# Causal attention: score chunks for the row maxima as four matmuls of 32 stationary columns instead of one of 128

## The chip, the cores and the metric

One core of one Trainium2 chip. The metric is the device time of one execution in microseconds. Before the change it was 1384.7 us, the median of 3 runs (1381.62 to 1389.24).

## What is computed

A block of a transformer with two sublayers, each behind a layer norm that is scaled and shifted by modulation rows. The first, in which the change lies, is causal attention with rotary embedding:

```python
h = _layernorm(x, axis=-1) * (1 + ca) + sa            # x: (4, 1024, 256)
q = rope(heads(h @ W_q.T + b_q))                       # 16 heads of 16
k = rope(heads(h @ W_k.T + b_k))
v = heads(h @ W_v.T + b_v)
scores = jnp.einsum('bhtd,bhsd->bhts', q, k)
mask = jnp.where(causal, 0.0, -jnp.inf)
probs = jax.nn.softmax((scores + mask) / jnp.sqrt(jnp.float32(dh)), axis=-1)
out = jnp.einsum('bhts,bhsd->bhtd', probs, v)
x = x + ga * (out.transpose(0, 2, 1, 3).reshape(b, t, d) @ W_o.T + b_o)
```

The second is an attention over the batch axis, a layer norm, eight experts with a limited capacity (their two weight matrices have no nonlinearity between them, so that their product can be formed beforehand) and a last layer norm.

## The kernel before

The program runs in four parts: `prepare` (line 60: modulation rows, first statistics), `attention` (the causal attention; the change is here), `batch_attention` (line 1101) and `experts` (line 1587). In the trace `attention` lasts until some 905 us.

Attention works in four rounds, one for each of the four batches, on heads in four groups (G = 4) of four heads (J = 4). Queries and keys are split into bf16 parts that are stacked on partitions, 6 x 16 = 96 rows (SROWS), so that one bf16 matmul gives a score of nearly fp32 precision. Each group of heads is scored twice:

- First for the maxima of the rows. A score chunk (`score_chunk`, the matmul on line 645) takes 128 queries of one head as stationary operand, 96 rows by 128 columns, and 128, 256, 384 or 512 keys as moving operand, and writes to one of two PSUM banks (`bank_ps`). VectorE takes the maximum of each row (`chunk_maximum`: line 949 with the causal mask for the chunk on the diagonal, line 953 without). There are 12 chunks for a head (`CHUNK`), 48 for a group, 768 in all. A bank is given to the next chunk but one when VectorE has read it (`bank_empty`). These two banks serve the projections for the next batch too (`project`, lines 614, 623, 630).
- Then for the exponentials. `scores_for_exp` (lines 667 and 669) gives scores transposed, keys on partitions, with the negative maxima as three more rows (99 rows); on the diagonal a mask of 128 columns is added by a matmul of its own (line 667). ScalarE takes the exponential from PSUM to `pt` (line 855). `weigh_values` (line 685) multiplies by the values: for each of four heads a stationary operand of 128 x 17 (16 values and a column of ones), moving `pt` in fp32, output at partitions 32 j of one bank `o_ps`. An fp32 matmul appears as two records.

A group of heads takes 12 steps (`STEP`), the first four and the last four of which cross the diagonal: their moving part is 512, 384, 256 or 128 columns for the scores and half of it for each of the two parts of the values. While group g is in its second pass, the chunks of group g + 1 run in between. The order on TensorE is written out in `one_round`: for each place (group and step) a chunk, scores for two heads, a chunk, scores for two heads, a chunk, the first part of the values of the step before, a chunk, the second part, and then what is left of the place's chunks. `chunks_at` says which chunks belong to a place, most often four. In the first group projections stand at the head of places. After the last group come nine places (`PIECES`), a transpose of the output or a product with W_o (lines 696, 704, 710), with two chunks behind each but the first; they belong to the next round. The last round has no projections and no chunks in its last group or pieces.

Ahead of the first round, the expert weights' products are formed on TensorE (`fold`: line 598, fp32, 256 columns, and line 601, fp32, 1 column, both 128 stationary columns). The first 64 chunks alternate with them, a chunk and then a piece of the fold. At the end of it ScalarE takes the folded bias (line 884), TensorE transposes it (line 774), VectorE adds to it, ScalarE sends it to memory (line 886) and waits for that transfer before it begins its first round.

Of the kernel before, what the change touches and what calls it, by code (L numbers as in the profile page):

```python
# [19 lines left out]
P = 128  # L20
# [21 lines left out]
SROWS = len(Q_PART) * DH  # L42
# [110 lines left out]

SLOTS = 4
CHUNKS = J * 12
STEPS = 12
PT_BUFS = 3

# [18 lines left out]
PIECES = 9  # L177
PLACES = [(g, s) for g in range(G) for s in range(STEPS)] + [(G, i) for i in range(PIECES)]

# [4 lines left out]
for _n in range(TRANSPOSES, PROJECT):  # L184
    PROJECT_AT[divmod(8 + _n - TRANSPOSES, STEPS)] = (_n,)


def at(place, first, every=2):

    s, rest = divmod(place[0] * STEPS + place[1] - first, every)  # L190
    return s if rest == 0 and 0 <= s < SLOTS and place[0] < G else None


EARLY = 2 * (PIECES - 1)
EARLY_STEP = STEPS - EARLY // 4


def chunks_at(place, last):
# [8 lines left out]
    if g == 0 and s < EARLY_STEP:  # L207
        rest, steps = CHUNKS - EARLY, EARLY_STEP - 1
        return [(1, ch) for ch in range(EARLY + rest * max(s - 1, 0) // steps, EARLY + rest * s // steps)]
# [16 lines left out]
FIRST_TURNS = {("project", n): n for n in range(PROJECT)}  # L226
FIRST_TURNS.update({(G, ch): PROJECT + ch for ch in range(CHUNKS)})
FIRST_TURNS.update({(G + 1, ch): PROJECT + CHUNKS + ch for ch in range(EARLY)})
MISC_TURNS = 20
# [11 lines left out]
def attention(nc, ins, hold):  # L241
# [4 lines left out]
    with ExitStack() as ctx:  # L246
# [16 lines left out]
        part = sb("part", [P, SLOTS, 3, T], BF16)  # L263
# [3 lines left out]
        qs = [sb(f"qs{n}", [P, J, T], BF16) for n in range(G)]  # L267
        ks = [sb(f"ks{n}", [P, J, T], BF16) for n in range(G)]
# [17 lines left out]
        bank_ps = ps("bank_ps", [P, 2, HALF])  # L286
# [13 lines left out]
        bank_for_act, bank_for_dve = sem("bank_for_act"), sem("bank_for_dve")  # L300
# [49 lines left out]
        def bank_empty(eng, r, use):  # L350

            turn = r.turns[use]
            eng.wait_ge(bank_read[turn % 2], r.bank_count(turn) + FREE)
# [233 lines left out]
        def _(pe):  # L587
            pe.wait_ge(w_in, 16 * 11)
            pe.wait_ge(o_zero, 1)

            def fold(e, m, f):

                n = EXPERT_BUF[e]
                if (m, f) == (0, 0):
                    pe.wait_ge(fold_in[n], 32 * EXPERT_BUF[:e + 1].count(n))
                    if e >= 2:
                        pe.wait_ge(w12_read, e - 1)
                product = nc.tensor.matmul(w12_ps[e % 2][:, m, :], w1[n][:, f, m * P:(m + 1) * P], w2[n][:, f, :],
                                           start=(f == 0), stop=(f == FC - 1))
                column = e * KC + m  # L600
                bias = nc.tensor.matmul(o_ps[:, column:column + 1], w2[n][:, f, m * P:(m + 1) * P],
                                        b1[:, e * FC + f:e * FC + f + 1], start=(f == 0), stop=(f == FC - 1))
                if (m, f) == (KC - 1, FC - 1):
                    product.then_inc(w12_full, 1)
                    bias.then_inc(fold_free, 1)
# [29 lines left out]
            def score_chunk(r, chunk):  # L635

                g, ch = chunk[0] % G, chunk[1]
                qt, k0, keys, _ = CHUNK[ch % len(CHUNK)]
                j = ch // len(CHUNK)
                if ch == 0:  # L640
                    pe.wait_ge(unit_in[g], r.batch(UNIT, UNIT + SENT) if chunk[0] < G else r.following(UNIT, UNIT + SENT))
                    if g == G - 1:
                        pe.sem_inc(scratch_free, 1)
                bank_empty(pe, r, chunk)
                nc.tensor.matmul(bank_ps[:, r.turns[chunk] % 2, 0:keys], qs[g][0:SROWS, j, qt * P:(qt + 1) * P],  # L645
                                 ks[g][0:SROWS, j, k0:k0 + keys], start=True, stop=True).then_inc(bank_for_dve, 1)

            def misc_empty(r, turn):
                pe.wait_ge(misc_read, r.misc_count(turn) + FREE)
# [1 line left out]
            def transpose_maxima(r, g):  # L651
                misc_empty(r, misc_turn("maxima", g))

                pe.wait_ge(m_ready, r.batch(G, g + 1 + FREE) if g else r.following(G, 1 + FREE))
                nc.tensor.transpose(misc_ps[0:J * NT, 0:P], negm[:], ident[:]).then_inc(misc_full, 1)

            def scores_for_exp(b, g, s, h):
# [4 lines left out]

                pe.wait_ge(exp_done, 2 * STEPS * G * b + (2 * STEPS * g + 2 * s + h - 1 + 2 * FREE))
                for i in range(2):
# [10 lines left out]
            def weigh_values(b, g, s, part):  # L675

                qh, kb, off, _ = STEP[s]
                pe.wait_ge(exp_done, 2 * STEPS * G * b + (2 * STEPS * g + 2 * s + 2 + 2 * FREE))
                if kb == 0 and part == 0:
# [35 lines left out]
            def one_round(r):  # L715
                b = r.b
                for place in PLACES:
# [6 lines left out]
                    def next_chunk():  # L724

                        for chunk in chunks:
                            score_chunk(r, chunk)
                            break
# [25 lines left out]
                    for chunk in chunks:  # L754
                        score_chunk(r, chunk)

            r = Round(0, first=True)
# [5 lines left out]
            for e in range(4):  # L763
                for piece in pieces:
                    fold(e, *piece)

            for i in range(CHUNKS + EARLY):
                if i == CHUNKS:
                    transpose_maxima(r, 0)
                score_chunk(r, (G, i) if i < CHUNKS else (G + 1, i - CHUNKS))  # L770
                fold(4 + i // len(pieces), *pieces[i % len(pieces)])
# [121 lines left out]
        def _(dve):  # L893
# [49 lines left out]
            def chunk_maximum(r, chunk):  # L943
                turn, ch = r.turns[chunk], chunk[1]
                qt, _, keys, diagonal = CHUNK[ch % len(CHUNK)]
                row = ch // len(CHUNK) * NT + qt
                c.wait(bank_for_dve)
                if diagonal:
                    ins = nc.vector.tensor_tensor_reduce(  # L949
                        out=junk[:, turn % 2, 0:keys], in0=bank_ps[:, turn % 2, 0:keys], in1=tri[:, HALF - keys:HALF],  # L950
                        scale=1.0, scalar=LOWEST, op0=ALU.add, op1=ALU.max, accum_out=mp[:, row, 0:1])
                else:
                    ins = nc.vector.tensor_reduce(mp[:, row, 1:2], bank_ps[:, turn % 2, 0:keys], AX.X, ALU.max)  # L953
                ins.then_inc(bank_read[turn % 2], 1)
# [1023 lines left out]
```

## Time and profile before

| | |
|---|---|
| median of 3 runs | 1384.7 us |
| profiled execution, its own time | 1380.85 us |
| span from first to last instruction | 1379.1 us |
| mean granted TensorE clock | 0.886 |
| matmul records on TensorE | 7,856 |
| score chunks, line 645 | 768 matmuls, mean 341 ns |
| scores for the exponentials, line 669 | 768 matmuls, mean 329 ns |
| mask of the diagonal, line 667 | 512 matmuls, mean 224 ns |
| values, line 685 | 3,072 records, mean 337 ns |
| exponential, line 855 on ScalarE | 384, mean 809 ns |
| maxima on VectorE, line 949 / line 953 | 488 ns / 690 ns mean |

PE is TensorE's matmul side, PEld its weight loads, which can overlap matmuls; DVE is VectorE, ACT is ScalarE, POOL is GpSimd, SP the engine that issues most transfers. A matmul's duration runs from its start to its modelled end, through the array, so matmuls that follow each other overlap in the records; the distance from start to start says how fast they go. 96\*128 in a row means 96 rows and 128 stationary columns. Busy time counts overlapping records once.

### The profile page before, as it was taken

To read this page: it belongs to the slowest core of one execution; us is meant where nothing else is said; L and a number is where in the kernel's file an instruction comes from. 1 tells how busy PE (TensorE), PEld (TensorE's weight loads), DVE (VectorE), ACT (ScalarE), POOL (GpSimd) and SP (SyncE) were. 2 spreads that over 40 slices of the span, in tenths; PEclk is the share of its full clock that TensorE was granted. 3 is DMA by queue.
4 is the path that set the end of the run, shared out by engine and by line. 5 is a ranking of instruction groups with operands and counts; after the bars stand their busy time and mean duration, and the time that the engine had idled before them with its cause. 6 is when DMAs were issued, how large, how long until landed. Compare 5 with 4: busy or idle time off the path is not lost. (4 is left out here: it accounts for less than half of the span.)

```text
span 1379.1 us, 20692 instructions
## 1 busy us (share of the span) xinstructions
PE 1050.1 (76%) x7856; PEld 597.6 (43%) x7856; DVE 788.5 (57%) x2238; ACT 564.5 (41%) x1017; POOL 334.0 (24%) x194
## 2 busy tenths in 40 slices
PE   2696969989889899799899889935998898702700
PEld 0385834434433444434344434423566665602600
DVE  2382745686665777665767688114566654520277
ACT  0220034456344555254564355712665554401122
POOL 1341001750104620216600110012011000048174
PEclk7798989999999999999999999976999999755955
DMA  4939791029270067150174500016012100072544
GB/s 141 322 138 263 147 129 32 1 95 109 30 141 2 1 139 93 54 91 1 70 110 54 91 23 3 2 57 201 16 30 91 49 1 0 1 151 96 179 116 122
DMA packets 95363, 117.01 MB, mean 85 GB/s; under 512 B 11727, under 2 KB 73000, under 8 KB 95137
## 3 DMA queue, kind: packets, MB, share of 16 engines
q1 hardware_dynamic: 85760, 103.32, 34.0%
q0 software_dynamic: 3072, 6.07, 1.5%
q10 hardware_dynamic: 6432, 6.30, 1.5%
q8 instruction: 62, 1.02, 0.4%
q14 instruction: 37, 0.30, 0.1%
HBM read 81.92 MB, written 35.68 MB: 85 GB/s over the span
## 5 line engine op out<-in xcount | busy, mean ns | idle before, releaser
L855 ACT ACTIVATE pt<-st_ps 128x1024 f32<-128x1024 f32 (+3 forms) x384 | 294.8, 809 | 246.5 <-PE st_ps L669 237.7
L949 DVE CUSTOM_DVE_ANT_0 junk<-bank_ps,tri 128x128 bf16<-128x128 f32 (+3 forms) x512 | 246.8, 488 | 141.1 <-PE bank_ps L645 131.0
L645 PE MATMUL bank_ps<-ks,qs 96*128 96x512 bf16 (+3 forms) x768 | 256.6, 341 | 51.2 <-DVE mp L953 25.3
L953 DVE TENSOR_REDUCE mp<-bank_ps 128x1 f32<-128x512 f32 x256 | 176.6, 690 | 82.8 <-PE bank_ps L645 74.9
L669 PE MATMUL st_ps<-qs,ks 99*128 99x512 bf16 (+3 forms) x768 | 201.0, 329 | 0.9 <-ACT pt L855 0.7
L685 PE MATMUL o_ps<-pt,vp 128*17 128x256 f32 (+3 forms) x3072 | 193.6, 337 | 0.1
L645 PEld LDWEIGHTS bank_ps<-ks,qs 96*128 96x128 bf16 x768 | 80.9, 105 | 197.7 <-issue 64.6
L667 PE MATMUL st_ps<-after,ident 128*128 128x128 bf16 x512 | 103.7, 224 | 12.9 <-ACT pt L855 11.7
L669 PEld LDWEIGHTS st_ps<-qs,ks 99*128 99x128 bf16 x768 | 74.9, 100 | 41.2 <-ACT pt L855 2.6
L685 PEld LDWEIGHTS o_ps<-pt,vp 128*17 128x17 f32 x3072 | 54.4, 96 | 82.1 <-issue 48.1
L667 PEld LDWEIGHTS st_ps<-after,ident 128*128 128x128 bf16 x512 | 50.2, 100 | 36.3 <-ACT pt L855 20.8
L623 PE MATMUL bank_ps<-ht,wqk 128*128 128x512 f32 x128 | 61.0, 608 | 2.0 <-DVE mp L953 2.0
L1240 PE MATMUL b_a_ps<-b_h_t,b_w_in 128*128 128x512 f32 x128 | 60.7, 619 | 1.6 <-ACT b_q L1360 0.9
L1448 POOL TENSOR_TENSOR b_hb<-b_h,b_bias_out 128x1024 f32<-128x1024 f32 x8 | 18.8, 2355 | 172.9 <-DVE y_all L1531 135.5
L556 POOL TENSOR_TENSOR xn<-xn,sw 128x512 f32<-128x512 f32 x16 | 20.3, 1266 | 166.5 <-DVEq L993 166.5
L1742 POOL DMA_INDIRECT slots_in<-y_all,e_to_i x32 | 31.4, 980 | 97.1 <-DVEq L1821 87.7
L504 POOL TENSOR_TENSOR sw<-qk,sin 128x1024 f32<-128x1024 f32 x16 | 37.6, 2353 | 68.7 <-ACT qk L811 61.7
L1384 ACT ACTIVATE b_pr<-b_s_ps,b_negm 128x128 f32<-128x128 f32 x128 | 45.2, 367 | 17.8 <-DVE b_negm L1515 17.6
L1835 DVE TENSOR_TENSOR e_res<-e_p_ps,held_b_sb 128x512 f32<-128x512 f32 x16 | 11.1, 692 | 72.1 <-PE e_p_ps L1679 72.1
L811 ACT ACTIVATE qk<-bank_ps,bqk 128x512 f32<-128x512 f32 x32 | 22.0, 687 | 70.4 <-PE bank_ps L623 70.4
L1670 PE MATMUL e_t_ps<-held_ident,e_rows 128*128 128x128 f32 x64 | 9.9, 311 | 52.5 <-DMA e_rows<-slots_in 52.5
L545 POOL COPY vp<-xb 128x2048 f32<-128x2048 f32 x4 | 7.6, 1890 | 169.8 <-ACTq L863 169.8
(211 smaller groups left out, 1758.6 us busy)
## 6 DMA issues: line engine op xcount, KB each, us to landing
qk_scratch<-part SPq DMA_DIRECT2D x16, 768.0 KB, 3.8
qs<-qk_scratch SPq DMA_DIRECT2D x96, 128.0 KB, 9.5
ks<-qk_scratch SPq DMA_DIRECT2D x96, 128.0 KB, 9.8
xn<-in_x SPq DMA_DIRECT2D x6, 1024.0 KB, 6.5
pt<-in_w_t SPq DMA_DIRECT2D x5, 1024.0 KB, 14.6
xb<-in_x SPq DMA_DIRECT2D x4, 1024.0 KB, 10.2
x<-xn SPq DMA_DIRECT2D x4, 1024.0 KB, 5.4
b_x<-x SPq DMA_DIRECT2D x32, 128.0 KB, 2.9
```

The source lines that it names most:

```text
L504: nc.gpsimd.tensor_tensor(sw[:, s % 2, :], qk[:, s, :], sin[:], ALU.mult).then_inc(t2_ready, 1)
L623: last = nc.tensor.matmul(bank, wqk[:, k, s * P:(s + 1) * P], ht[:, k, half * HALF:(half + 1) * HALF], start=(k == 0), stop=(k == KC - 1))
L645: nc.tensor.matmul(bank_ps[:, r.turns[chunk] % 2, 0:keys], qs[g][0:SROWS, j, qt * P:(qt + 1) * P], ks[g][0:SROWS, j, k0:k0 + keys], start= ...
L667: nc.tensor.matmul(st_ps[:, h, i, off:off + P], ident16[:], after16[:], start=True, stop=False, skip_group_check=True)
L669: last = nc.tensor.matmul(st_ps[:, h, i, off:HALF], ks[g][0:SROWS + MROWS, j, kb * P:(kb + 1) * P], qs[g][0:SROWS + MROWS, j, qh * HALF + ...
L685: last = nc.tensor.matmul(o_ps[32 * j:32 * j + DH + 1, lo:hi], vp[:, kb, J * g + j, :], pt[:, s % PT_BUFS, j, lo:hi], start=(kb == 0 and p ...
L855: nc.scalar.activation(pt[:, s % PT_BUFS, 2 * h:2 * h + 2, off:HALF], st_ps[:, h, :, off:HALF], ACT.Exp, scale=DH ** -0.5).then_inc(exp_do ...
L949: ins = nc.vector.tensor_tensor_reduce(out=junk[:, turn % 2, 0:keys], in0=bank_ps[:, turn % 2, 0:keys], in1=tri[:, HALF - keys:HALF], scal ...
L953: ins = nc.vector.tensor_reduce(mp[:, row, 1:2], bank_ps[:, turn % 2, 0:keys], AX.X, ALU.max)
L1240: last = nc.tensor.matmul(a_ps[:, m, :], w_in[:, k, first:first + P], h_t[:, k, :], start=(k == 0), stop=(k == KC - 1))
L1384: nc.scalar.activation(pr[k % 3][:, a, :], s_ps[:, a // 2, (a % 2) * P:(a % 2 + 1) * P], ACT.Exp, bias=negm[k % 2][:, a:a + 1], accum_out= ...
L1742: nc.gpsimd.indirect_dma_start(out=slots_in, out_offset=bass.IndirectOffsetOnAxis(ap=to_i[:, t:t + 1], axis=0), in_=y_all[:, t, :], in_off ...
```

## The change

In `score_chunk` the one matmul of 128 stationary columns becomes four of 32 columns each, with the same moving operand; piece i writes to partitions 32 i to 32 i + 31 of the same bank. The wait stands ahead of the first, the signal to VectorE behind the last. The scores for the exponentials stay at full width.

```diff
+COLUMNS = 32
...
+            def in_columns(out, lhs_t, rhs, start, stop):
+
+                for i in range(P // COLUMNS):
+                    part = slice(COLUMNS * i, COLUMNS * (i + 1))
+                    last = nc.tensor.matmul(out[part], lhs_t[:, part], rhs, start=start, stop=stop, skip_group_check=True)
+                return last
...
                 bank_empty(pe, r, chunk)
-                nc.tensor.matmul(bank_ps[:, r.turns[chunk] % 2, 0:keys], qs[g][0:SROWS, j, qt * P:(qt + 1) * P],
-                                 ks[g][0:SROWS, j, k0:k0 + keys], start=True, stop=True).then_inc(bank_for_dve, 1)
+                in_columns(bank_ps[:, r.turns[chunk] % 2, 0:keys], qs[g][0:SROWS, j, qt * P:(qt + 1) * P],
+                           ks[g][0:SROWS, j, k0:k0 + keys], True, True).then_inc(bank_for_dve, 1)
```

## Rows read from the trace of the kernel before

**Rows 1.** The page, busy time by engine

```profile
PE 1050.1 (76%) x7856; PEld 597.6 (43%) x7856; DVE 788.5 (57%) x2238; ACT 564.5 (41%) x1017; POOL 334.0 (24%) x194
```

**Rows 2.** Busy time by stretch, with granted clock, DMA share and GB/s last

```profile
121.00:181.00 60.00, 50.93 (x322) 45.40 (x322) 36.62 (x115) 2.57 (x5) 0.00 (x0) 0.90 0.87 201
181.00:905.00 724.00, 640.24 (x5602) 293.92 (x5603) 464.13 (x1387) 367.57 (x493) 176.22 (x83) 0.96 0.34 59
869.00:879.00 10.00, 9.07 (x144) 5.20 (x141) 0.68 (x2) 7.23 (x13) 0.00 (x0) 1.00 0.02 3
```

**Rows 3.** Waits of PE, 181 to 905 us: total us, times, longest

```profile
PE bank_ps L645 <- DVE mp L953: 25.3, 26, 3.5
...
PE misc_ps L710 <- DVEq L992: 10.6, 9, 1.4
PE bank_ps L645 <- DVE mp L949: 7.2, 14, 1.3
```

**Rows 4.** Waits, 112 to 182 us

```profile
PE st_ps L598 <- DMA pt<-in_w: 6.0, 1, 6.0
```

**Rows 5.** Timeline of ACT, 180 to 191.5 us: start, duration, idle before

```profile
190.36 1.94 ACT L855 ACTIVATE pt<-st_ps 128x1024 f32<-128x1024 f32 x2 [7.13 <-DMA b<-b_sb]
```

**Rows 6.** Timeline of PE, 500 to 512 us

```profile
501.62 0.31 PE L685 MATMUL o_ps<-pt,vp 128*17 128x64 f32 x8
501.86 0.39 PE L645 MATMUL bank_ps<-ks,qs 96*128 96x512 bf16 x1
...
503.89 0.63 PE L685 MATMUL o_ps<-pt,vp 128*17 128x256 f32 x8
504.45 0.39 PE L645 MATMUL bank_ps<-ks,qs 96*128 96x512 bf16 x1
504.77 0.63 PE L685 MATMUL o_ps<-pt,vp 128*17 128x256 f32 x8
505.33 0.39 PE L645 MATMUL bank_ps<-ks,qs 96*128 96x512 bf16 x1
505.56 0.60 PE L669 MATMUL st_ps<-qs,ks 99*128 99x512 bf16 x2
```

**Rows 7.** Groups by form, 181 to 905 us: busy us, mean ns, idle before

```profile
L953 DVE TENSOR_REDUCE mp<-bank_ps 128x1 f32<-128x512 f32 x236 | 162.8, 690 | 76.6 <-PE bank_ps L645 69.0 <-DVE xb L937 2.2 <-DVE sw L990 1.4
...
L685 PE MATMUL o_ps<-pt,vp 128*17 128x256 f32 x1536 | 120.2, 392 | 0.0
...
L685 PEld LDWEIGHTS o_ps<-pt,vp 128*17 128x17 f32 x3072 | 54.4, 96 | 82.1 <-issue 48.1 <-ACT pt L855 24.8
```

**Rows 8.** Timeline of PEld, 500 to 512 us

```profile
504.77 0.13 PEld L685 LDWEIGHTS o_ps<-pt,vp 128*17 128x17 f32 x8 [0.23 <-issue]
505.33 0.10 PEld L645 LDWEIGHTS bank_ps<-ks,qs 96*128 96x128 bf16 x1 [0.42 <-issue]
505.34 0.32 PEld L669 LDWEIGHTS st_ps<-qs,ks 99*128 99x128 bf16 x2
```

**Rows 9.** Timeline of PEld, 14.5 to 16.3 us

```profile
15.18 0.09 PEld L101 LDWEIGHTS p_rows_ps<-p_wmod,p_silu 128*4 128x4 f32 x1 [0.34 <-issue]
16.12 0.30 PEld L106 LDWEIGHTS p_cols_ps<-p_silu,p_wmod 128*128 128x128 f32 x2 [0.86 <-issue]
```

**Rows 10.** Timeline of PE, 133.5 to 135.6 us

```profile
133.91 0.22 PE L645 MATMUL bank_ps<-ks,qs 96*128 96x128 bf16 x1
133.97 0.65 PE L598 MATMUL st_ps<-pt 128*128 128x256 f32 x2
134.45 0.28 PE L601 MATMUL o_ps<-b,pt 128*128 128x1 f32 x2
134.59 0.38 PE L645 MATMUL bank_ps<-ks,qs 96*128 96x512 bf16 x1
134.81 0.60 PE L598 MATMUL st_ps<-pt 128*128 128x256 f32 x2
135.24 0.28 PE L601 MATMUL o_ps<-b,pt 128*128 128x1 f32 x2
```

## The prediction

> **What bounds the kernel now.** I read the busy shares first [rows 1], then the same by stage [rows 2]. The stage from 181 to 905 us is the causal attention's four rounds: TensorE is busy for 640 of 724 us at a granted clock of 0.96 (near its upper level of 2.4 GHz), VectorE for 464, ScalarE for 368. So TensorE sets the pace there, and what it waits for is small: the waits of its matmuls for the maxima's banks sum to 25.3 + 7.2 us, those for the bank of a round's last products to 10.6 [rows 3]. Before it, from 121 to 181, TensorE is busy for 51 of 60 us with expert products between score chunks; its wait for a weight transfer is one of 6 us [rows 4], ahead of the stretch in which chunks and products alternate. Its end is on the path: ScalarE sends the folded bias out then, and waits 7.13 us for it to land before the first exponential at 190.36 [rows 5]. A later end moves all that follows.
>
> The reader should then see what lies between two matmuls. In an ordinary step TensorE runs chunk, scores, chunk, scores, chunk, values, chunk, values [rows 6]. The values' matmuls have 17 stationary columns each and write at partitions 0, 32, 64, 96: they are column tiles already. Eight of them, four heads in two fp32 passes, last 392 ns each by the mean [rows 7], yet the next line starts 0.56 us after the first, so four run at a time. That is the evidence that four tiles of 32 columns will run side by side too, and that the change doesn't quadruple the streaming.
>
> **What a change of geometry costs.** A full-width chunk of 512 keys is followed by full-width scores after 0.23 us (505.33 to 505.56), and one of 128 keys hands on to a full-width product after 0.06 [rows 10], so 0.22 of the 0.23 is streaming. The same chunk is followed by tiled values after 0.32 (504.45 to 504.77): **0.10 us to go in**. Eight tiled matmuls of 256 columns are followed by a full-width chunk after 0.56, where two passes stream 0.44; eight of 64 columns after 0.24 where two passes stream 0.12 [rows 6]: **0.12 us to come out**, of which I give 0.02 to the staggered starts of the four tiles. The weight loads say why: in full width the scores' load starts 0.01 us after the chunk's matmul did, under it; across a change the load waits for the whole stream plus 0.1 (504.77, 505.33) [rows 8]. That it is the geometry and not the number format shows at the start, fp32 on both sides: 512 fp32 columns stream in 0.43 to 0.44; the last load of 4 stationary columns starts at 15.18, with the matmul before its own, so two streams or 0.86 remain; the full-width load starts at 16.12, 0.94 later [rows 9]; while fp32 and bf16, both full width, follow each other without a loss (133.91 to 133.97) [rows 10].
>
> The Trainium skill, TensorEngine Tiling (Array Packing), Key Properties, says that a change of tiling mode, not of tile, drains the engine. By that rule, the trace agrees. The values' eight loads are done 0.13 us after the first began, though each lasts 0.096 [rows 7, 8]: the loads of four tiles overlap too, and the sum has no term for them. The same page (Feature Incompatibilities) says that column tiling excludes the fast weight load, which speaks against this change: if four loads of 32 columns ran bare and in turn, an estimate from 32 columns at 1.2 GHz (TensorE: Matmul & The Clock Gate, LDWEIGHTS) is 0.1 us a chunk, and the sum would be some 40 us higher.
>
> **The change, part by part.** The arithmetic, the banks, VectorE's work and all waits are what they were; each chunk's wait stands before its first piece and its signal behind its last. Added are 3 x 768 = 2,304 matmuls and as many loads. What costs is where geometry changes. I counted by walking the order that the code writes (three rounds with projections, one last round, from the first place to the last):
> - before: 650 changes, all at the values' lines; after: 881.
> - removed, 538: 298 from chunk to values, 240 from values to chunk.
> - added going in, 415: 324 from scores to chunk, 91 from projections, transposes or output products to chunk.
> - added coming out, 354: 320 from chunk to scores, 34 from chunk to fp32 lines of full width.
>
> In an ordinary step four go and four come, so it is even; the excess comes from steps without values beside them (the first of a group), from chunks beside projections, and from the pieces at a round's end.
> Added: 415 x 0.10 = 41.5; 354 x 0.12 = 42.5; the 34 fp32 loads, now bare, 0.05 each (two products after a 128-key chunk take 0.48 instead of 0.43 [rows 10]) = 1.7. Removed: 538 x 0.10 = 53.8. A hand-over inside tiled mode has no row of its own; between 0 and 0.02, the stagger; I take 0.01, 5.4. Together 85.7 - 53.8 + 5.4 = **+37.3 us** of TensorE's time in the rounds.
> Hidden of that: the bank waits of 32.5 us come in 40 places [rows 3]; most stand at a chunk behind scores, where up to four added changes (0.43) lie between the chunk whose bank is awaited and this one. 40 x 0.2 = 8 us, half of the most. At the rounds' ends 48 changes lie beside waits of 10.6 us; 5 us of them vanish. Rounds: 37.3 - 13 = **+24**. Neither cover goes away; if VectorE becomes late next, it is where values with 64 columns stand between chunks (0.24 us today, 0.1 less after), since its pass over 512 keys takes 0.69 [rows 7].
> The expert stage: 64 chunks stand between a 1-column fp32 product and a 256-column one, both full width. Going in is free or nearly so: the two 1-column products and the chunk's start lie 0.14 apart (134.45 to 134.59), and stream plus 0.10 fits in it; at most 0.10. Coming out costs 0.12 plus 0.05 for the bare fp32 load. 64 x 0.17 = **+11**, at most 17. VectorE doesn't cover it: 37 us busy of 60 [rows 2]. The transfers don't either, since the wait lies ahead of the stretch [rows 4]; if I am wrong in this, it takes at most its 6 us off.
> Sum: +35 us. On the profiled execution's 1380.85 us that is 1416; the median of the runs is 3.9 above it, so 1384.7 + 35 = **1420 us**.
>
> Bounds of this case: nothing hidden, 0.02 for a hand-over, 0.10 more for each expert chunk: 37.3 + 5.4 + 17 = +60, 1445. All 43.1 us of waits swallow their full length: 37.3 - 43.1 + 11 = +5, 1390.
>
> **Rivals.**
> 1. *The waits take it all* (chance 0.08): 1390, no change that can be measured. For: VectorE's bank waits are as large as the net. Against: they sit in 26 + 14 places, the changes in 769.
> 2. *A change between bf16 tiles and bf16 full width is free* (0.06), the side on which it ends faster: every drain in the rows has fp32 tiles on one side. Place: chunk to scores and back, 644 of the 769. Left are the stagger (320 x 0.02 = 6), the 91 and 34 changes beside fp32 lines (9 + 6), the experts' 11, and the removed 48.4: -16, 1369. It decides where such a change costs under about 0.03 us. Against it: bf16 full width beside an fp32 tile pays just what fp32 beside fp32 pays, and a drain should ask for nothing but the geometry.
> 3. *Chunk and values drain between them although both are tiled* (0.04), by the format: the removed 48.4 don't come back, 1384.7 + 83 = 1468.
> 4. *The four pieces don't overlap as the values do*, say at half rate for bf16 (0.03), or the change isn't tiles at all. All chunks hold 294,912 columns, 123 us of streaming at 0.213 us for 512: half rate adds 123 us, 1540; one after another three times that. Against: the values' rows.
> 5. *The matmuls can't be fed so fast* (0.04). The stage has 5,602 matmul records in 724 us and will have 7,714, one in 97 ns; its densest 10 us ran one in 69 [rows 2]. Only the shortest steps on the diagonal, with 40 matmuls then, ask for more; two in each of 15 groups that have chunks, up to 1 us each, are 0 to 30 us, up to 1450. The Trainium skill, TensorE: Matmul & The Clock Gate (Wait — 56ns, not 53.3ns?), gives about 62 ns for a MATMUL where the sequencer's microcode decodes it; that estimate puts the limit just under those 69.
>
> **How the numbers follow.** Forecast 0.75. 0.5%, 7 us, is about what a measurement of this kernel can tell from no change. Faster: rival 2 and 0.01 of 1, 0.07. Same: the rest of rival 1 and the lowest edge of the forecast, 0.08. Slower: 0.85. The range 1396 to 1446 holds the forecast but its edges (0.72), rival 5 for the most part and a little of rival 1, near 0.8.
>
> **What the next profile would show.** Chunk lines as x4 of 96*32, starts a few ns apart, mean still near 390 ns for 512 keys: if near 700, rival 4. Scores' loads after a chunk 0.33 us behind it, not under it: if they still start beside it, rival 2. Between a chunk and values no gap, 0.22 to 0.23: if 0.32, rival 3. The expert stage 10 to 17 us longer, each round 5 to 9 us longer, TensorE's bank waits smaller. The forecast is wrong if the attention's rounds don't grow, or grow by over 50 us.

## The result: 1457.4 us, slower by 5%, and outside the range

The changed kernel takes 1457.38 us, the median of 4 runs (1452.57 to 1468.62), beside 1386.69 us for the kernel before on the same chip. The ratio is 1.0526 (95% interval 1.0454 to 1.0598); in a later series of its own it was 1.0605 (1.0577 to 1.0633). The direction was forecast. The size, +71 and later +83 us instead of +35, was not, and it lies above the range. The profiled execution took 1452.57 us with a span of 1450.8, 71.7 more than before.

### The profile after

The page, first busy time by engine, then the granted clock in 40 slices of some 36 us, the instruction queue, and the score chunks' group:

```profile
PE 1124.1 (77%) x10160; PEld 640.2 (44%) x10160; DVE 787.5 (54%) x2238; ACT 568.6 (39%) x1017; POOL 334.3 (23%) x194
...
PEclk7796555999999999989999999995899999855955
...
q8 instruction: 80, 1.31, 0.4%
...
L596 PE MATMUL bank_ps<-ks,qs 96*32 96x512 bf16 (+3 forms) x3072 | 275.5, 353 | 47.6 <-DVE mp L961 26.7
```

Of this group, the pieces over 512 keys in the four rounds (246.7 to 992.6 us):

```profile
L596 PE MATMUL bank_ps<-ks,qs 96*32 96x512 bf16 x1412 | 142.3, 393 | 23.8 <-DVE mp L961 22.2 <-DVE mp L957 1.4
```

The same lines of the kernel before:

```profile
PEclk7798989999999999999999999976999999755955
...
q8 instruction: 62, 1.02, 0.4%
```

TensorE has exactly the 2,304 records more that were counted, and 74 us more of busy time than in [rows 1]. The four pieces of a chunk run side by side: 1,412 pieces over 512 keys, of 393 ns each, take 142.3 us of busy time, which is what 353 chunks took before (139.1 us, 396 ns each). What was not forecast stands in the clock row: from the fourth slice on, four slices read 6 5 5 5 where before there was 8 9 8 9.

The stages, cut at the first product of the expert stage (127.9 and 128.6 us), at the first matmul of the first round (181.1 and 246.7) and at the last output product of the fourth (915.8 and 992.6). The last three columns are the granted clock, the DMA share and GB/s; before first, then after:

```profile
127.90:181.10 53.20, 50.64 (x321) 45.30 (x321) 36.38 (x113) 2.57 (x5) 0.00 (x0) 0.95 0.84 181
...
181.10:915.80 734.70, 648.52 (x5631) 299.78 (x5631) 466.13 (x1389) 367.57 (x493) 180.01 (x86) 0.96 0.34 58
```

```profile
128.60:246.70 118.10, 116.42 (x510) 82.60 (x510) 37.18 (x113) 2.57 (x5) 0.00 (x0) 0.50 0.41 84
...
246.70:992.60 745.90, 661.01 (x7742) 308.45 (x7743) 463.62 (x1389) 371.30 (x493) 180.49 (x86) 0.96 0.33 57
```

The expert stage's alternation went from 53.2 to 118.1 us, +64.9. The four rounds together, for which +24 was forecast, went from 734.7 to 745.9, +11.2. Before the alternation lie +0.7 us, behind the rounds -5.1; together 71.7. So the loss is where the sum had put +11, and the clock beside it is 0.50, TensorE's lower level of 1.2 GHz, for all of the stretch, where it was 0.95 before.

How that looks one chunk at a time (timeline of PE in the changed kernel; start, duration):

```profile
128.63 1.22 PE L606 MATMUL st_ps<-pt 128*128 128x256 f32 x2 [6.43 <-DMA pt<-in_w]
...
133.52 0.62 PE L596 MATMUL bank_ps<-ks,qs 96*32 96x512 bf16 x4
134.07 1.22 PE L606 MATMUL st_ps<-pt 128*128 128x256 f32 x2
135.09 0.43 PE L609 MATMUL o_ps<-b,pt 128*128 128x1 f32 x2
135.44 0.62 PE L596 MATMUL bank_ps<-ks,qs 96*32 96x512 bf16 x4
```

From one chunk of 512 keys to the next it takes 1.92 us. In the kernel before, once its clock had gone up, a chunk of 512 keys and its products took 0.78, from this line to the chunk at 133.91 [rows 10]:

```profile
133.13 0.38 PE L645 MATMUL bank_ps<-ks,qs 96*128 96x512 bf16 x1
```

Both kernels wait some 6 us for keys and again some 6 us for weights just ahead, and by the trace's records of the granted clock both fall to the lower level at 119 us. The kernel before is back at the upper one at 132.8 us, five microseconds after its first product. The changed one stays down until 259.4, past the end of the stage. The Trainium skill (TensorE: Matmul & The Clock Gate, Part 1: The HAM clock gate) says that the low clock is the default and that activity on TensorE releases it; the fall in the two waits and the return at 132.8 in the kernel before agree, but from 128.6 to 246.7 us here TensorE was busy by its records almost without a gap, 116.42 of 118.10 us in the row above, and the clock was not released.

### The profile page after: what moved, and what is told of

It reads as the page before. It is cut to its first block and busy times, and to the rows that moved or that the text cites. A ratio compares the mean times of both kernels' runs of the same rounds, so it can differ in the third digit from the quotient of the medians.

```text
span 1450.8 us, 25300 instructions
## 1 busy us (share of the span) xinstructions
PE 1124.1 (77%) x10160; PEld 640.2 (44%) x10160; DVE 787.5 (54%) x2238; ACT 568.6 (39%) x1017; POOL 334.3 (23%) x194
## 5 line engine op out<-in xcount | busy, mean ns | idle before, releaser
L596 PE MATMUL bank_ps<-ks,qs 96*32 96x512 bf16 (+3 forms) x3072 | 275.5, 353 | 47.6 <-DVE mp L961 26.7
L677 PE MATMUL st_ps<-qs,ks 99*128 99x512 bf16 (+3 forms) x768 | 205.0, 332 | 0.9 <-ACT pt L863 0.7
L693 PE MATMUL o_ps<-pt,vp 128*17 128x256 f32 (+3 forms) x3072 | 185.9, 331 | 4.9 <-issue 4.9
L596 PEld LDWEIGHTS bank_ps<-ks,qs 96*32 96x32 bf16 x3072 | 78.9, 95 | 215.8 <-issue 82.4
L693 PEld LDWEIGHTS o_ps<-pt,vp 128*17 128x17 f32 x3072 | 81.4, 99 | 52.7 <-issue 14.6
L677 PEld LDWEIGHTS st_ps<-qs,ks 99*128 99x128 bf16 x768 | 65.8, 99 | 39.5 <-issue 15.7
L675 PEld LDWEIGHTS st_ps<-after,ident 128*128 128x128 bf16 x512 | 45.3, 99 | 51.2 <-issue 22.9
L800 ACT ACTIVATE o_sb<-st_ps 128x512 f32<-128x512 f32 x8 | 4.8, 595 | 147.3 <-PE st_ps L606 131.7
L606 PE MATMUL st_ps<-pt 128*128 128x256 f32 x96 | 49.5, 616 | 6.4 <-DMA pt<-in_w 6.4
```

The lines of the kernel that those rows point to most:

```text
L596: last = nc.tensor.matmul(out[part], lhs_t[:, part], rhs, start=start, stop=stop, skip_group_check=True)
L675: nc.tensor.matmul(st_ps[:, h, i, off:off + P], ident16[:], after16[:], start=True, stop=False, skip_group_check=True)
L677: last = nc.tensor.matmul(st_ps[:, h, i, off:HALF], ks[g][0:SROWS + MROWS, j, kb * P:(kb + 1) * P], qs[g][0:SROWS + MROWS, j, qh * HALF + ...
L693: last = nc.tensor.matmul(o_ps[32 * j:32 * j + DH + 1, lo:hi], vp[:, kb, J * g + j, :], pt[:, s % PT_BUFS, j, lo:hi], start=(kb == 0 and p ...
```

## The experiments

### One part of the change at a time

`e1_rounds_only` leaves the expert stage's chunks at full width, `e2_experts_only` the rounds', `e3_scores_too` goes on from the first: in the rounds the scores for the exponentials and the masks are given out in pieces too, so that chunk, scores and values have one geometry.

```diff
 # e1: only the rounds (e2 the other way round: if r.first)
+                give_out = in_columns if not r.first else nc.tensor.matmul
-                in_columns(bank_ps[:, r.turns[chunk] % 2, 0:keys], ...
+                give_out(bank_ps[:, r.turns[chunk] % 2, 0:keys], ...
 # e3: e1, and
-                        nc.tensor.matmul(st_ps[:, h, i, off:off + P], ident16[:], after16[:],
-                                         start=True, stop=False, skip_group_check=True)
-                    last = nc.tensor.matmul(st_ps[:, h, i, off:HALF], ...
+                        in_columns(st_ps[:, h, i, off:off + P], ident16[:], after16[:], True, False)
+                    last = in_columns(st_ps[:, h, i, off:HALF], ...
```

What was expected of `e1_rounds_only`:

> The 64 chunks in the expert stage go back to full width, those of the rounds stay in four pieces. Theory A (TensorE's clock never comes back in the expert stage, and that is most of the loss): the stage runs at the upper level again, as before from about 133 us on, the first round starts near 181 us, and 5 to 20 us over the kernel before remain, 1392 to 1407. Theory B (the changes of geometry cost more in the rounds than I summed): 50 us or more remain, 1437 or above.

What was expected of `e2_experts_only`:

> Only the 64 chunks in the expert stage are in four pieces. Theory A: the stage stays at a granted clock of 0.5, the first round starts near 247 us, 55 to 70 us over the kernel before, 1442 to 1457. Theory B: the stage costs its 11 to 17 us at the upper level, 1398 to 1404.

What was expected of `e3_scores_too`:

> As the rounds-only kernel, and the scores for the exponentials with their masks in four pieces as well, so that chunks, scores and values all are column tiles and a change of geometry is left only beside projections, transposes and output products. If 0.10 to 0.12 us a change is the whole price in the rounds: the 650 changes of before nearly vanish, some 190 remain, 460 x 0.11 = 50 us of TensorE's time less than before, of which waits for VectorE give back a half: 1335 to 1365. If pieces have a price of their own (starts, bare loads, more instructions): 1375 or above.

Measured beside 1378.84 us for the kernel before: e1 1409.6 us, ratio 1.0234 (1.0161 to 1.0307); e2 1444.51, 1.0472 (1.0386 to 1.0557); e3 1406.48, 1.0213 (1.013 to 1.0296). The same 30 us of the expert stage in e1 and in e2 (windows of one execution each):

```profile
150.00:180.00 30.00, 29.14 (x196) 26.32 (x195) 22.39 (x72) 1.20 (x2) 0.00 (x0) 1.00 0.64 138
```

```profile
150.00:180.00 30.00, 30.00 (x134) 21.32 (x135) 9.21 (x29) 0.60 (x1) 0.00 (x0) 0.50 0.29 84
```

In e1 VectorE takes 22.39 us worth of maxima in this time at clock 1.00, in e2 9.21 at 0.50. The first round begins at 182.7 us in e1 and at 246.7 in e2, the same 246.7 as in the whole change. So 64 chunks of the 768 carry the larger part, and the rounds do cost something by themselves: 31 us by the medians, more than the 5 to 20 that the theory of the clock had left for them. The two parts, 31 and 66 us, sum to more than the whole's 71 or 83, but each has some 10 us to either side; by the spans of the profiled executions they are 25.6 and 59.0, in sum 84.6, beside 71.7 and 79.7 for the whole in its two.

e3 bears on the price of a change of geometry. TensorE has only 195 changes in its rounds instead of 650, and its busy time fell below that of the kernel before. Yet the rounds took 755.4 us, 20.7 more than before, and the kernel missed the 1335 to 1365 us expected of it by 40 (rounds of e1, then of e3, then e3's waits: total, times, longest):

```profile
182.70:945.10 762.40, 670.45 (x7742) 311.96 (x7743) 464.21 (x1389) 372.00 (x493) 180.43 (x86) 0.95 0.33 56
```

```profile
181.00:936.40 755.40, 621.35 (x11582) 335.66 (x11583) 460.95 (x1389) 369.23 (x493) 180.71 (x86) 0.93 0.33 58
```

```profile
PE st_ps L596 <- issue: 21.2, 8, 7.2
PE o_ps L693 <- issue: 9.8, 4, 4.3
PE bank_ps L596 <- issue: 9.5, 3, 7.4
```

49 us less of busy time than in e1, 27 less than before (648.52), but 40.5 us in 15 waits that nothing in the profile releases. One of them in the timeline:

```profile
343.20 0.33 PE L596 MATMUL bank_ps<-ks,qs 96*32 96x384 bf16 x1
350.93 0.51 PE L596 MATMUL bank_ps<-ks,qs 96*32 96x384 bf16 x3 [7.40 <-issue]
```

Between the first and the second of four pieces, which wait for no semaphore, TensorE stands still for 7.40 us. Such a stall costs more than its own length: eight of the stretches at the lower clock level in e3's rounds, 54 us in all, begin during one or within 4 us of its start. The rounds spend 99.0 us at the lower level in e3 and 61.5 in the kernel before. This is taken up again below.

### Is it the clock or the geometry?

If the clock is what costs the 50 us, the same code should be quick when TensorE comes out of its two waits at the upper level. In `e4_busy_wait` it does products that nothing reads while it would wait: they write to a bank of `st_ps` that is overwritten later. That is useless work added, nothing else changes.

```diff
+            def keep_busy(n):
+                for _ in range(n):
+                    nc.tensor.matmul(st_ps[:, 0, 1, :], wqk[:, 0, 0:P], ht[:, 0, 0:HALF], start=True, stop=True)
...
+                if i == 0:
+                    keep_busy(14)
                 (the first score chunk)
+                if i == 0:
+                    keep_busy(15)
                 (the first expert product)
```

> The changed kernel with 14 and 15 full-width products of no use (into a bank that nobody reads) in the two waits for transfers of 6 us ahead of the first chunks of the expert stage, so that the clock doesn't fall there. Theory A1 (the stage only fails to lift a clock that fell in the waits): the stage then runs at the upper level, some 64 x 0.17 = 11 us longer than before, first round near 192 us. Theory A2 (the pattern of chunks in pieces and products doesn't hold the clock either): it falls soon after 128 us and the first round starts at 235 to 247 us.

One run gave 1438.0 us. An fp32 product is two records and takes 0.89 us, so 29 of them are more than the two waits hold: the first expert product begins at 140.8 us instead of 128.6. From it to the first round, however, it takes 68.0 us instead of 118.1. `e11_busy_fit` repeats this with seven products in each place, which fit, beside `e10_changed_again`, the unaltered change.

> The changed kernel itself, on the chip and beside the runs of before that the next two have, since the rounds alone (+31 us) and the expert stage alone (+66 us) sum to more than the +71 us of the first comparison. If the sum holds and the first comparison was low by its scatter: 90 to 100 us over the kernel before. If the two overlap: 65 to 80 us again, with less time at the lower clock in the rounds than the rounds-only kernel had (82 us).

> The changed kernel with 7 and 7 full-width products of no use in the two waits for transfers, which last 6 us each, so that they fill them without a delay and the clock stays up. What is left is the price of the geometry itself: the expert stage from its first product to the first round 64 to 72 us instead of 118, and the kernel 35 to 55 us over before. If the clock falls in spite of them: 65 us or more.

Measured beside 1380.1 us: e10 1462.82 us, 1.0605 (1.0577 to 1.0633), +83 and between the two theories; e11 1413.26, 1.024 (1.0213 to 1.0267), +33, just under what was expected. **Fourteen products that nothing reads make the changed kernel 50 us faster.** The timeline of e11 around the waits and some chunks later, and its windows (the waits, then the stage):

```profile
115.91 6.25 PE L602 MATMUL st_ps<-ht,wqk 128*128 128x512 f32 x14
122.30 0.24 PE L596 MATMUL bank_ps<-ks,qs 96*32 96x128 bf16 x4
122.47 6.28 PE L602 MATMUL st_ps<-ht,wqk 128*128 128x512 f32 x14
128.71 0.70 PE L611 MATMUL st_ps<-pt 128*128 128x256 f32 x2
...
139.71 0.40 PE L596 MATMUL bank_ps<-ks,qs 96*32 96x512 bf16 x4
140.04 0.70 PE L611 MATMUL st_ps<-pt 128*128 128x256 f32 x2
140.57 0.28 PE L614 MATMUL o_ps<-b,pt 128*128 128x1 f32 x2
140.78 0.24 PE L596 MATMUL bank_ps<-ks,qs 96*32 96x128 bf16 x4
```

```profile
119.00:129.00 10.00, 9.87 (x27) 4.11 (x26) 0.30 (x2) 0.22 (x1) 0.62 (x1) 1.00 1.09 300
...
128.70:196.70 68.00, 65.64 (x512) 49.98 (x512) 37.09 (x113) 2.58 (x5) 0.00 (x0) 1.00 0.71 146
```

The products begin at the same 128.7 us, so the transfers were not helped; only the clock is 1.00. The stage's +64.9 us therefore divides into 118.1 - 68.0 = 50.1 for the clock, and 68.0 - 53.2 = 14.8 for the rest. The kernel before was itself at the lower level for its first 5 us of these 53.2. The same stage with full-width chunks and the same 7 and 7 products (`e12_between_and_busy`, below) ran at 1.00 throughout and took 50.9 us:

```profile
128.00:178.90 50.90, 48.32 (x321) 43.48 (x321) 36.42 (x113) 2.57 (x5) 0.00 (x0) 1.00 0.86 186
```

Beside it the geometry costs 68.0 - 50.9 = 17.1 us at the upper level, 0.27 us a chunk. The timeline of e11 shows the same for one chunk of 512 keys: 1.07 us from 139.71 to 140.78, where it was 0.78. The chunk is followed after 0.33 (0.22 before), the two 256-column products take 0.53 (0.43 [rows 10]), and the 1-column products lie 0.21 ahead of the next chunk (0.14 [rows 10]): coming out 0.11, the bare fp32 load 0.10, going in 0.07.

### What keeps the clock down

`e5_tiny_tile` and `e6_tiny_full` are the kernel before, with one more bf16 matmul of one moving column behind each of the 64 chunks of the expert stage, of 32 stationary columns in e5 and of 128 in e6. Its result is overwritten; the chunks are at full width.

```diff
                 (the score chunk of the expert stage, full width)
+                nc.tensor.matmul(st_ps[0:32, 0, 1, 0:1], qs[0][0:SROWS, 0, 0:32], ks[0][0:SROWS, 0, 0:1], start=True, stop=True)
```

> The kernel before, its 64 chunks of the expert stage at full width, with one more matmul behind each: 32 stationary columns, 1 moving column, into a bank that nobody reads. It brings the two changes of geometry with hardly any streaming. If the pauses at the changes keep TensorE's clock from coming back: granted 0.5 from about 120 us to the first round, which then starts at 235 to 250 us. If it is the chunks' streaming in quarters that does it: the clock comes back near 133 us as before, and the first round starts at 193 to 201 us.

> The control: the same additional matmul of 1 moving column, but 128 stationary columns, so no change of geometry. By both theories the clock comes back near 133 us; the first round starts at 183 to 190 us. If it stays low here too, an additional short matmul is enough, whatever its geometry.

One run each, beside 1382.5 us: e5 1445.61, e6 1426.98. The clock was low in both. The first round began at 245.8 us in e5, as expected if pauses at the changes keep the clock down, but at 233.1 in e6, where 183 to 190 was expected. With that the reason given for e5 falls. Timelines of e5 and of e6, each with its window at 150 us:

```profile
133.81 0.59 PE L645 MATMUL bank_ps<-ks,qs 96*128 96x512 bf16 x1
134.33 0.19 PE L771 MATMUL st_ps<-ks,qs 96*32 96x1 bf16 x1
134.45 1.22 PE L598 MATMUL st_ps<-pt 128*128 128x256 f32 x2
...
150.00:180.00 30.00, 30.00 (x102) 21.37 (x100) 9.26 (x28) 0.60 (x1) 0.00 (x0) 0.50 0.25 79
```

```profile
136.07 0.59 PE L645 MATMUL bank_ps<-ks,qs 96*128 96x512 bf16 x1
136.45 0.21 PE L771 MATMUL st_ps<-ks,qs 96*128 96x1 bf16 x1
136.52 1.20 PE L598 MATMUL st_ps<-pt 128*128 128x256 f32 x2
...
150.00:180.00 30.00, 30.00 (x112) 23.39 (x111) 10.44 (x31) 1.19 (x2) 0.00 (x0) 0.50 0.25 81
```

A single 1-column matmul per chunk, without any tile, keeps TensorE at the lower level until 247.3 us (259.3 in e5). So tiles are not needed for it, and neither are four pieces. Each of the two is a single run, but their pattern is that of all ten. In the five profiles whose stage is that of the kernel before (it, e1, e3, e8, e9) the clock is up again between 131.7 and 135.9 us; in the five whose stage starts at the lower level with pieces or added matmuls (the change, e10, e2, e5, e6) it stays down beyond the stage's end, every time. What it is in one matmul of one column that does so, these runs don't tell.

### The price of a change, alone

`e8_between_values` gives out in pieces only the chunk that stands between the two parts of the values: 149 chunks of the 768, each with tiles on both sides. The expert stage is as before, and the changes in the rounds go from 650 to 352, none added.

```diff
-            def score_chunk(r, chunk):
+            def score_chunk(r, chunk, pieces=False):
...
+                give_out = in_columns if pieces else nc.tensor.matmul
...
-                            next_chunk()
+                            next_chunk(pieces=s > 0 and part == 0)
```

> Only the chunk that stands between the two parts of the values goes out in four pieces; the expert stage and all other chunks are full width. It takes two of the four changes of geometry out of most steps and adds none, with a quarter of the rounds' additional instructions. By 0.10 to 0.12 us a change, some 170 chunks: 340 x 0.11 = 37 us of TensorE's time; with half of it given back to waits for VectorE, 1350 to 1368 beside 1379. If the rounds lose by missing instructions and not by changes: still under before, as few are added. If pieces cost by themselves: 1379 or above.

1363.93 us beside 1382.5, the median of 5 runs, and within what was expected, though of 149 chunks instead of some 170: **0.9842 (0.9816 to 0.9868), 1.6% faster than the kernel before.** A step of it, its rounds, and two of its waits:

```profile
345.78 0.38 PE L654 MATMUL bank_ps<-ks,qs 96*128 96x512 bf16 x1
346.09 0.63 PE L694 MATMUL o_ps<-pt,vp 128*17 128x256 f32 x8
346.54 0.40 PE L596 MATMUL bank_ps<-ks,qs 96*32 96x512 bf16 x4
346.76 0.61 PE L694 MATMUL o_ps<-pt,vp 128*17 128x256 f32 x8
347.31 0.23 PE L654 MATMUL bank_ps<-ks,qs 96*128 96x128 bf16 x1
```

```profile
182.60:898.20 715.60, 617.56 (x6077) 315.14 (x6078) 465.96 (x1389) 367.50 (x493) 180.06 (x86) 0.96 0.34 60
```

```profile
PE bank_ps L654 <- DVE mp L962: 32.7, 33, 3.9
...
PE bank_ps L654 <- issue: 1.3, 1, 1.3
```

The full-width chunk hands on to the values after 0.31; the values hand on to the pieces after 0.45, what their two passes stream, and the pieces to the values after 0.22: nothing drains. Back to full width it is 0.55. TensorE's busy time in the rounds fell from 648.52 to 617.56, by 31.0 us for 298 changes, 0.104 each. The time of the rounds fell by 19.1. Most of the rest went into waits for VectorE: for the 512-key maxima the wait grew from 25.3 to 32.7 us. The Trainium skill (TensorEngine Tiling (Array Packing), Key Properties) says that a change of mode drains TensorE and one of tile within a mode does not; these rows agree, with 0.104 us for the one and 0.22 us of bare streaming in the other.

`e12_between_and_busy` adds e11's fourteen products to e8.

> The kernel with only the chunk between the values in pieces, and the same 7 and 7 products. Before loses some 5 us of the stage at the lower level, half of it time: 1 to 3 us under the kernel without them, 1376 - 18 - 2, a ratio of 0.981 to 0.984. If the products delay the first chunk or first product: as much above it as they delay.

It took 1364.76 us beside 1380.1, 0.989 (0.9857 to 0.9922), where 0.981 to 0.984 was expected: nothing on top of e8 that can be measured. The stage of e8 gets back to the upper level by itself. In the two profiles the first round begins 3.7 us earlier with the products (178.9 against 182.6 us), and that does not show in the whole time, whose runs lie 14 us apart.

### The stalls without a releaser

If they come with the mere length of TensorE's instruction stream, they should appear without tiles. `e9_more_instructions` is the kernel before with twelve waits behind each chunk of the rounds, on a semaphore that has long had its value.

```diff
+                if not r.first:
+                    for _ in range(12):
+                        pe.wait_ge(w_in, 16 * 11)
```

> The kernel before, all at full width, with satisfied waits behind each chunk of the rounds, so that TensorE's instruction stream there is as long as with the pieces, at the same work in the array. If the stalls of 2 to 8 us without a releaser, which the profiles with pieces show in the rounds, are a matter of instructions that aren't there yet: one or more such stalls of over 1.2 us appear here too, at stretches with transfers. If they come with the tiles: none appears, as in the kernel before.

1468.51 us in one run beside 1382.5. A stall in it (timeline of PE), and one of the changed kernel:

```profile
364.42 0.63 PE L688 MATMUL o_ps<-pt,vp 128*17 128x256 f32 x8
369.78 1.11 PE L699 MATMUL misc_ps<-ident,o_sb 128*128 128x128 f32 x4 [4.73 <-issue]
```

```profile
416.62 0.60 PE L693 MATMUL o_ps<-pt,vp 128*17 128x256 f32 x4
418.87 0.40 PE L693 MATMUL o_ps<-pt,vp 128*17 128x256 f32 x2 [1.65 <-issue]
```

e9 has two stalls of this size, 4.7 and 4.6 us, and the kernel before has none. So they don't need tiles. The rounds of e9 grew by 91.9 us. Of the 83 that are left some 17 are the clock, by the estimate given in the next section (95.6 us at the lower level instead of 61.5), and the others are the 704 x 12 waits themselves, some 8 ns each.

How such stalls go with the transfers on the queue that the page calls instruction (stalls are idle times before a matmul in the rounds that PE's waits list under "issue"):

| | packets on that queue | stalls | us in all |
|---|---|---|---|
| before | 62 | none | 0 |
| e2 | 64 | none | 0 |
| e8 | 66 | 1 | 1.3 |
| e12 | 66 | 4 | 4.0 |
| e1 | 79 | 3 | 8.8 |
| the change | 80 | 4 | 5.5 |
| the same again (e10) | 80 | 4 | 7.4 |
| e3 | 109 | 15 | 40.5 |
| e9 | 79 | 2 of over 1 us, beside many of up to 0.5 | 9.3 for the two |

Each stall of over 1.1 us has such a transfer inside it or beginning up to 2.5 us ahead: at 415.7 us for the one above, at 366.4 and 588.2 for e9's two, at 347.7 for e3's of 7.40. Most transfers bring none, for the rounds of the changed kernel hold 61 of them and those of the kernel before 45. That instructions arrive late is what these records suggest; no run held the stream's length and moved the transfers alone, so it is not shown.

## Why the prediction was wrong

By its own steps:

- **Geometry costs, tiles run together.** Right. The chunks are x4 of 96*32 with 393 ns for 512 keys, as forecast; between chunk and values there is no drain; chunk to full-width scores takes 0.33 us:

```profile
552.95 0.40 PE L596 MATMUL bank_ps<-ks,qs 96*32 96x512 bf16 x4
553.28 0.23 PE L675 MATMUL st_ps<-after,ident 128*128 128x128 bf16 x1
```

- **"The expert stage: ... 64 x 0.17 = +11, at most 17."** This is the step that failed, by 54 us. The sum was priced in rows at the upper level, 133.91 and later, and took the level itself for given. The clock had fallen in the two waits ahead, one of which stands in [rows 4], and the lead was in the windows: [rows 2] had 0.90 for that stretch, where the rounds had 0.96. The question that was not asked is whether the altered pattern would bring the clock back. It doesn't, and 50.1 us are that. The rest is a size: going in was called free and costs 0.07, the bare fp32 load was put at 0.05 and costs 0.10; by the stage it is 0.27 a chunk instead of 0.17, 17.1 us instead of 11 where both kernels run at the upper level. With the clock held up, the whole change costs +33 us (e11), close to the forecast of +35, but that agreement is in part luck: this term was too low and the next one too high.
- **The rounds, +24.** Alone 31 us by the medians (22 to 42 by the interval), in the profiles of the whole change +11.2 and +18.1, of e1 +27.7, of e11 +30.6. Much of this scatter is the clock: the rounds spend 61.5 us at the lower level before, 53.7, 71.9, 81.6 and 102.5 in these four. With each such microsecond taken to cost half of itself, an estimate, they come to +15, +13, +18 and +10. The part behind the rounds bears that rule out, since it has the same code in all: 208.6 us at the lower level and 463.3 in all before, 198.1 and 458.2 in the changed kernel, 201.8 and 459.5 or 459.6 in e10 and e1. That is the -5.1 of the stages above. So the term was too high, by its prices and by its cover.

  The prices: where the clock is up, the distances from start to start in the rounds (medians) give the prices. A way in costs 0.09 behind scores of 512 columns (0.309 us to the chunk instead of 0.218), and a removed one was worth 0.09 to 0.10 (chunk of 512 keys to values 0.319 before, 0.225 after). A way out costs 0.11 (chunk to scores 0.332 instead of 0.226), and a removed one was worth 0.12 (values of 256 columns to chunk 0.559 before, 0.435 after). The sum had put the 240 removed ways out at 0.10, those added at 0.12, and 5.4 us on hand-overs inside the tiled mode that cost nothing. With these prices and its own counts (the trace has three changes more than its 881) it comes to some +19 us of TensorE's time, an estimate, instead of 37.3; the busy time rose by 12.5 us (the change) and 21.9 (e1).

  The cover: the waits for the maxima, from which 8 us were to vanish, are 26.7 + 7.0 us now, 25.3 + 7.2 in [rows 3], and those for a round's last products stayed (13.1 us before, 13.2 after, over all four rounds). TensorE's idle time in the rounds went from 86.2 to 84.9 us, 5.5 of it stalls that nothing releases, so some 7 us of waiting did vanish, elsewhere: behind the exponentials (11.7 to 7.3), and for banks after the projections (5.0 to 1.3 behind ScalarE's `qk`). Prices too high and cover too large are misses of opposite sign.
- **Rival 2**, free between bf16 and bf16, falls with the 0.33 above, rival 3 with the 0.23 between chunk and values, rival 4 with the 393 ns. Rival 1 falls with e1.
- **Rival 5**, that the matmuls can't be fed, had its place wrong. What showed is whole stalls, 5.5 us of the changed kernel's time and 40 of e3's, and not a slower pace: chunks of 128 keys hand on to the scores after 0.172 us (median), the 0.06 they stream and the 0.11 of the way out. It is small here, and it is what ate e3's gain.
- **The fast weight load**, for which the prediction's estimate gave 0.1 us a chunk and 40 us more (0.1 us for each of the 704 chunks of the rounds would be 70): four loads of 32 columns start a few ns apart and are done together within 0.10 us at 140.78 us in e11, 0.16 at 552.85 in the changed kernel, and the rounds came out below their term. No such cost.
- **What stays open:** what it takes for the clock to come back (e6 shows only that one matmul of one column tips it); and, beyond what follows the stalls, why the rounds of one and the same kernel spend 54 us at the lower level in one execution and 72 in another.

## What to carry to other kernels

Price a stage at both levels of TensorE's clock whenever something waits ahead of it: look at the granted clock where the stage begins, and ask what brings it back. Where it doesn't come back, some work for TensorE in the wait is worth more than trimming the stage. Give an operation the geometry of its two neighbours: giving out in tiles only the chunks that stand between tiles gained 1.6%, while the same edit on every chunk put in more changes (769) than it took out (538).

## What was not expected of the hardware

- TensorE can be busy for 118 us almost without a gap and stay at 1.2 GHz (0.50 from 128.6 to 246.7 us), while the same instructions run at 1.00 throughout if they begin at the upper level (68.0 us in e11). Where the stage began at the lower level, a matmul of one column between a chunk and its product was enough to keep it there (e5, e6).
- A drain costs 0.07 to 0.12 us at the upper level, going in or coming out, and a load of an fp32 product laid bare behind it about 0.10.
- TensorE stands still for up to 7.4 us between matmuls that wait for nothing, with a transfer on the instruction queue close by, and more often with a longer stream of instructions: no such stall in the 7,856 matmuls before, four in 10,160 (the change), fifteen in 13,808 (e3), and two of over 4 us in 7,856 matmuls with 8,448 waits added (e9).
